# Splitting the mixed embedding rows once per step on all partitions, and projecting them in two halves of the TensorE array

## The edit

The rounded rows and the remainder become two tiles of 128 partitions, written by one ScalarE copy and one VectorE subtraction per step for both groups. The projection becomes four pairs of matmuls over 64 rows: group 0 uses the upper half of the partitions, group 1 the lower. Both groups are projected at one place of the step; the older step's second Gram product stands before it and the odd slot behind it. The shift is prepared for both halves of the partitions.

```diff
-        upair = sb("upair", [P, 2, 512], F32R)
-        ushift = sb("ushift", [P, 2, 512], F32R)
+        u_hi, u_lo = sb("u_hi", [P, 512], F32R), sb("u_lo", [P, 512], F32R)
+        shift_m = sb("shift_m", [P, 512], F32R)
+        shift_w = sb("shift_w", [P, E], F32R)
...
-            def project(s, n, g):
-                pe.wait_ge(a_hi, s * 2 * STEPS + 2 * n + g + 1)
-                pe.wait_ge(d_lo_u, s * 2 * STEPS + 2 * n + g + 1)
+            def project(s, n):
+                pe.wait_ge(a_hi, s * STEPS + n + 1)
                 if after(s, n):
-                    pe.wait_ge(d_t, s * 2 * STEPS + 2 * n + g - 1)
-                pe.matmul(ps_y[g][:, :], wg_hi[:], upair[:, g, :], start=True, stop=False)
-                pe.matmul(ps_y[g][:, :], wg_lo[:], ushift[:, g, :], start=False, stop=True).then_inc(s_y, 1)
+                    pe.wait_ge(d_t, s * 2 * STEPS + 2 * n)
+                half = [slice(DS * g, DS * g + DS) for g in range(2)]
+                for g in range(2):
+                    pe.matmul(ps_y[g][:, :], shift_w[half[g], :], shift_m[half[g], :], start=True, stop=False)
+                for g in range(2):
+                    pe.matmul(ps_y[g][:, :], wg_hi[half[g], :], u_hi[half[g], :], start=False, stop=False)
+                for g in range(2):
+                    pe.matmul(ps_y[g][:, :], wg_lo[half[g], :], u_hi[half[g], :], start=False, stop=False)
+                pe.wait_ge(d_lo_u, s * STEPS + n + 1)
+                for g in range(2):
+                    pe.matmul(ps_y[g][:, :], wg_hi[half[g], :], u_lo[half[g], :], start=False,
+                              stop=True).then_inc(s_y, 1)
...
-                    if last:
-                        project(*last, 0)
-                    run_slot(stage, SLOTS, 2 * n + 1, front, b)
-                    if last:
-                        project(*last, 1)
                     if older:
                         gram_y(*older, 1)
+                    if last:
+                        project(*last)
+                    run_slot(stage, SLOTS, 2 * n + 1, front, b)
...
-            def u_high(s, n, g):
+            def u_high(s, n):
                 act.wait_ge(s_u, s * STEPS + n + 1)
-                nc.scalar.activation(upair[0:DS, g, :], ps_u[DS * g:DS * g + DS, :], ACT.Copy)
-                nc.scalar.activation(ushift[0:DS, g, :], ps_u[DS * g:DS * g + DS, :], ACT.Copy).then_inc(a_hi, 1)
+                nc.scalar.activation(u_hi[:], ps_u[:, :], ACT.Copy).then_inc(a_hi, 1)
...
-            def u_low(s, n, g):
-                dve.wait_ge(a_hi, s * 2 * STEPS + 2 * n + g + 1)
-                V.tensor_tensor(upair[DS:P, g, :], ps_u[DS * g:DS * g + DS, :],
-                                upair[0:DS, g, :].bitcast(F32), ALU.subtract).then_inc(d_lo_u, 1)
+            def u_low(s, n):
+                dve.wait_ge(a_hi, s * STEPS + n + 1)
+                V.tensor_tensor(u_lo[:], ps_u[:, :], u_hi[:].bitcast(F32), ALU.subtract).then_inc(d_lo_u, 1)
...
                     if last:
-                        u_low(*last, 0)
+                        u_low(*last)
                     run_slot(stage, slots, 2 * n, front, b)
                     if now:
                         variance_s(*now)
-                    if last:
-                        u_low(*last, 1)
```

More of the change, by code:

```diff
@@ L434, in mix_features @@
                 else:
-                    pe.wait_ge(a_hi, s * 2 * STEPS + 2 * n)
-                    pe.wait_ge(d_lo_u, s * 2 * STEPS + 2 * n)
+                    pe.wait_ge(a_hi, s * STEPS + n)
+                    pe.wait_ge(d_lo_u, s * STEPS + n)
                 k = n % 4
@@ L776, in steps @@
                     if last:
-                        u_high(*last, 0)
-                        u_high(*last, 1)
+                        u_high(*last)
                     run_slot(stage, slots, 2 * n, front, b)
@@ L860, in _ @@
             link(V.tensor_copy(wg_hi[:], ps_u[:, 0:P]))
[L862 to L872, removed]
+            link(V.tensor_tensor(wg_lo[:], ps_u[:, 0:P], wg_hi[:].bitcast(F32), ALU.subtract))
+            split(link, V, shift_t[:, 0, :], shift_w[:], bsr[:], shift_t[:, 1, :], shift_t[:, 2, :],
+                  rowmask[:, 0:1], rowmask[:, 1:2])
+            link(V.tensor_copy(shift_w[:], shift_t[:, 0, :]))
+            link(V.tensor_copy(shift_t[:, 0, 0:PJ], ps_y[1][:, 0:PJ]))
+            split(link, V, shift_t[:, 0, 0:PJ], shift_m[:, 0:PJ], shift_t[:, 0, 0:PJ], shift_t[:, 1, 0:PJ],
+                  shift_t[:, 2, 0:PJ], rowmask[:, 2:3], rowmask[:, 3:4])
+            link(V.tensor_copy(shift_m[:].rearrange("p (s q) -> p s q", q=PJ),
+                               shift_t[:, 0, 0:PJ].unsqueeze(1).to_broadcast([P, BS, PJ])))
             dve.wait_ge(pp, 3)
@@ L1073, in _, with split @@
             steps(SUPERS, SUPERS - 1)
-def split(link, V, tmp, dst, src, hi, lo, take_hi, take_lo):
-    link(V.tensor_copy(dst, src))
-    link(V.tensor_copy(hi, dst.bitcast(F32)))
+def split(link, V, out, rounded, src, hi, lo, take_hi, take_lo):
+    link(V.tensor_copy(rounded, src))
+    link(V.tensor_copy(hi, rounded.bitcast(F32)))
     link(V.tensor_tensor(lo, src, hi, ALU.subtract))
     link(V.tensor_scalar(hi, hi, take_hi, None, ALU.mult))
-    link(V.scalar_tensor_tensor(dst, lo, take_lo, hi, ALU.mult, ALU.add))
+    link(V.scalar_tensor_tensor(out, lo, take_lo, hi, ALU.mult, ALU.add))
 def constants():
@@ L1147 @@
     rowmask = np.zeros((P, 4), np.float32)
-    rowmask[DS:DS + 4] = [[1, 0, 1, 0], [1, 0, 0, 1], [0, 1, 1, 0], [0, 1, 0, 1]]
+    for half in range(2):
+        rowmask[DS * half:DS * half + 4] = [[1, 0, 1, 0], [1, 0, 0, 1], [0, 1, 1, 0], [0, 1, 0, 1]]
     vectors = {"gs": x["L0_rec_gs"].reshape(P, 1), "gd": x["L0_rec_gd"].reshape(P, 1),
```

## The computation

```python
x = layer_norm(dense_t @ Wd.T, gd, bd)
y = layer_norm(jnp.einsum('bnd,ed->bne', sparse_t, Ws), gs, bs)
y = jnp.einsum('bne,pn->bep', y, Wsi)
y = layer_norm(y, gsi, bsi)
T = jnp.concatenate([x[:, None, :], jnp.swapaxes(y, 1, 2)], axis=1)
Z = jnp.einsum('bnd,bmd->bnm', T, T)
z = layer_norm(Z[:, TRIL_I, TRIL_J] @ Wl.T, gl, bl)[:, :384]
h = jnp.concatenate([z, r_dense_t], axis=1)
h = relu(h @ W_top1 + b_top1)
h = relu(h @ W_top2 + b_top2)
return h @ W_top3
```

## The kernel as it stood

| what | before |
|---|---|
| median time of three runs | 731.7 us |
| the profiled execution: its span | 732.8 us |
| TensorE matmul busy | 599.6 us (82%) |
| ScalarE busy | 586.3 us (80%) |
| VectorE busy | 522.1 us (71%) |
| GpSimd busy | 405.8 us (55%) |
| the chain that ended last | PE 45%, ACT 33%, issue 10%, DVE 9% |
| VectorE subtraction for the remainder (L912) | 128 of 64x512, 689 ns each |

### Profiler output for the unedited kernel

One profiled execution on the slowest core, in us unless ns is written; L12 is line 12 of the kernel. 1 busy time (PEld: TensorE's weight loads), 2 busy tenths in 40 slices (PEclk: granted clock), 3 DMA queues, 4 the chain that ended last, 5 costly groups with the idle time before them and its releaser, 6 DMA issues.

```text
span 732.8 us, 11627 instructions
## 1 busy us (share of the span) xinstructions
PE 599.6 (82%) x3529; PEld 500.8 (68%) x3529; DVE 522.1 (71%) x1114; ACT 586.3 (80%) x1473; POOL 405.8 (55%) x437
## 2 busy tenths in 40 slices
PE   3876756767877998998878989997878989986888
PEld 2655555746766787886766878876667778865666
DVE  3797788765868888686868888675878887771431
ACT  0589889886999889997999889896999899894313
POOL 5777777777777777776757566664756500000000
PEclk9999899997999999999999999999999999995989
DMA  6211113111212111112111111111111100000000
GB/s 203 54 27 26 25 27 98 24 28 26 53 26 56 27 26 26 26 26 56 26 40 34 22 24 23 23 24 48 25 49 23 23 0 1 1 1 0 1 1 0
DMA packets 16069, 22.93 MB, mean 31 GB/s; under 512 B 7265, under 2 KB 7905, under 8 KB 15743
## 3 DMA queue, kind: packets, MB, share of 16 engines
q0 software_dynamic: 13312, 13.66, 9.8%
q1 hardware_dynamic: 2687, 8.41, 3.5%
HBM read 22.03 MB, written 0.01 MB: 30 GB/s over the span
## 4 chain that ended last, share of the span: by engine, by line
PE 45%; ACT 33%; issue 10%; DVE 9%; DMA 1%; SPq 0%; ACTq 0%; DVEq 0%
PE ps_b L532 17%; PE ps_z L462 9%; ACT gram_all L681 7%; ACT upair L656 5%; ACT gram_early L681 5%; ACT ushift L657 4%; PE ps_u L441 4%; PE ps_t L426 3%; PE ps_y L452 3%; DVE var_y L939 3%; ACT std_y L667 2%; PE ps_y L453 2%; ACT embt L645 2%; ACT ysq L663 2%; PE ps_t L418 1%
## 5 line engine op out<-in xcount | busy, mean ns | idle before, releaser
L366 POOL DMA_INDIRECT emb<-in_table,rows_now x416 | 400.7, 963 | 174.2 <-issue 119.0
L681 ACT ACTIVATE gram_all<-ps_z 32x128 f32<-32x128 f32 x416 | 159.7, 384 | 20.0 <-PE ps_z L462 15.0
L462 PE MATMUL ps_z<-tvec 128*128 128x136 f32 x1024 | 148.2, 290 | 11.2 <-ACT gram_all L684 6.1
L462 PEld LDWEIGHTS ps_z<-tvec 128*128 128x128 f32 x1024 | 138.2, 199 | 22.0 <-issue 14.5
L912 DVE TENSOR_TENSOR upair<-ps_u,upair 64x512 fp32r<-64x512 f32 x128 | 88.2, 689 | 14.3 <-issue 6.1
L939 DVE TENSOR_REDUCE var_y<-ysq 128x16 f32<-128x512 f32 x128 | 83.3, 680 | 19.6 <-ACT ysq L663 18.6
L426 PE MATMUL ps_t<-gram,embt 128*128 128x128 f32 x416 | 63.1, 291 | 39.3 <-ACT embt L645 38.6
L452 PE MATMUL ps_y<-upair,wg_hi 128*128 128x512 f32 x128 | 62.5, 489 | 39.1 <-issue 34.9
L946 DVE TENSOR_TENSOR tvec<-ps_y,rstd_y 128x512 f32<-128x512 f32 x128 | 88.5, 692 | 4.4
L426 PEld LDWEIGHTS ps_t<-gram,embt 128*128 128x128 f32 x416 | 55.5, 198 | 48.3 <-ACT embt L645 45.2
L663 ACT ACTIVATE ysq<-ps_y 128x512 f32<-128x512 f32 x128 | 72.2, 597 | 16.3 <-PE ps_y L453 16.2
(11 more groups left out here) (159 smaller groups left out, 968.5 us busy)
## 6 DMA issues: line engine op xcount, KB each, us to landing
emb<-in_table,rows_now POOLq DMA_INDIRECT x416, 2.4
dense<-in_dense SPq DMA_DIRECT2D x8, 512.0 KB
feat<-in_Wl SPq DMA_DIRECT2D x1, 1280.0 KB, 10.3
feat<-in_W SPq DMA_DIRECT2D x1, 1280.0 KB, 5.6
zn<-in_W SPq DMA_DIRECT2D x1, 512.0 KB, 10.9
big<-in_c_big SPq DMA_DIRECT2D x1, 231.0 KB
ids<-in_ids SPq DMA_DIRECT2D x1, 208.0 KB, 2.5
inds<-in_c_inds SPq DMA_DIRECT2D x1, 170.0 KB, 6.9
```

Of the source, the lines that this page charges most:

```text
L366: nc.gpsimd.indirect_dma_start(emb[b][:, i, g, :], None, a["table"], bass.IndirectOffsetOnAxis(ap=rows_now[it][:, g, i:i + 1], axis=0),).t ...
L462: mm = pe.matmul(ps_z[:, t // 2, (t % 2) * TW:(t % 2 + 1) * TW], tv[:, 0:4 * PJ], tv, start=True, stop=True)
L681: nc.scalar.activation(dst[r, 0:PJ, :].rearrange("p q (b t) -> p b t q", b=2), src[r, :, :, PJ * j:PJ * (j + 1)], ACT.Copy)
```

## Forecast, written ahead of the run

No one engine was taken to bound the steady part: ScalarE, TensorE and VectorE pass results in fixed orders. A 2.0 us wait less 0.8 us of stalls, 1.2 us in 64 steps, adds 77 us: 808 us, between 755 and 860.

## Measured

Run time went up by 26.6%.

The changed kernel takes 929.7 us (median of four runs, 924.98 to 934.74) against 733.1 us for the kernel before in the same comparison: 1.266 times as long, 95% interval 1.258 to 1.274. The profiled execution spans 925.9 us, against 732.8 us.

The account below looks back on a forecast made before the run.

Parts of the forecast that it names:

- The wait: TensorE, before the moved second Gram product, stands for ScalarE's copies of the first: 2.0 us per step with signals.
- The stalls that go away: Existing stalls in each step that disappear and pay about 0.8 us of the 2.0 us wait.
- The step it was read from: The one profiled step shown, 10.0 us between first copies of mixed rows; its estimate applied to each of 64 steps.
- ScalarE's saving: Four 64-row copies become one of 128 partitions: 1.75 us less per step, 112 us of busy time in all.
- The halves of the array: Projection's half-array matmul pairs run together; if one after the other, some 50 us more.
- The way to the other side: Gram-copy wait falls into TensorE's idle time; half of 1.75 us per step comes through: 676 us; faster by over 1%: 0.13.

## Afterwards

### Why the prediction was right in its cause and wrong in its size

The main cause is the new order, not the split. The older step's second Gram product now stands ahead of the projection, but it needs the one Gram tile that ScalarE is still emptying; TensorE works in order, so the projection and the odd slot, a piece of the dense network, stand still behind that wait. With this order alone, put into the kernel before, the kernel took 931.1 us, against 929.7 us for the full change; with the split kept and the product put back behind the odd slot it took 716.6 us.

The prediction named this cause and its direction, but forecast 808 us, between 755 and 860 us. Its sum took a wait of 2.0 us per step, less 0.8 us for old stalls that the wait replaces, and so 1.2 us in each of 64 steps, 77 us. Point by point:

- The wait. TensorE's waits for the Gram copies rose from 8.6 to 129.3 us in the profiled executions, 121 us or 1.9 us in each of 64 steps. That term was right.
- The stalls that go away. One old stall did vanish, TensorE's idle time before the projection: 39.1 us before and 0.0 after, 0.6 us per step where 0.8 was taken. Wait less stalls is 82 us, near the 77 us of the sum.
- The step that failed is that the sum ended there. What the wait does to the rest of TensorE's work it put at nothing, without a reason. The runs showed two costs in that place. Matmul busy time rose from 599.6 to 674.2 us, plus 75 us, and TensorE's wait for ScalarE's copy of the turned rows rose from 38.6 to 68.7 us, plus 30 us. The four terms, +121 - 39 + 30 + 75, make 187 of the 193 us by which the span grew.
- The cause of the busy time. The mean granted clock fell from 0.960 to 0.886. In one step it was 1.00 ahead of a wait of 1.95 us and 0.59 in the 3.55 us behind it. After the wait, pairs of the projection took 0.43 us each instead of 0.23 us: for 512 columns that fits the lower of the two levels, 1.2 in place of 2.4 GHz. The Trainium skill, in "TensorE: Matmul & The Clock Gate", section "HAM oscillation — how this bites in real kernels", tells of matmul bursts that run at the lower clock because each follows a wait, there for DMA and longer than most waits here. The trace agrees on the slow matmuls behind a wait, here for another engine's copies. With the wait filled by matmuls whose result is thrown away, the kernel fell from 929.7 to 891.8 us at a clock of 0.935, and the busy time of the other matmuls from 674.2 to 614.1 us: at least 38 us of the loss are the clock's. With the product put back behind the odd slot, the busy time is 612.6 us, so some 62 of the 75 us come with the order and 13 with the split; the order alone, put into the kernel before, adds 60 us (659.3 us).
- The step it was read from. The sum took one step for all 64. That step did grow by 1.2 us, from 10.0 to 11.2 us, but it was one of the mildest: TensorE had stood 1.26 us in it before the second projection, twice the mean, and that stall went. The mean step grew by 3.1 us, from 9.9 to 13.0 us. In a step with transposes in its odd slot the trace shows how the wait for the turned rows comes about. ScalarE copies the odd slot's result before it squares the projection, and behind the squares stand the second Gram copy, the turned rows, their product and the next first product. Each of these waits for the one before it, a closed loop of 13.5 us in one such step, and the copies of the next first product began only at its end.
- ScalarE's saving. It was said to come to 112 us of busy time and to be lost in waits. The copies' busy time fell from 149.9 to 38.1 us, ScalarE's in all by 100 us, and its waits for the projection before the squares rose from 16 to 94 us: right.
- The halves of the array. The prediction took the two matmuls of a pair to run together, and held back 50 us for the case that they don't. They run together: at the full clock a pair of 64-row matmuls starts 0.23 us after the last pair, as a single matmul of 128 rows and as many columns does. The Trainium skill, in "TensorE: Matmul & The Clock Gate", section "Part 3: Packing small matmuls — row/col tiling", says that small matmuls at different tile positions run concurrently in the array; the trace agrees with that 0.23 us.
- The way to the other side. The prediction's strongest case for a faster kernel had the new wait fall into time in which TensorE idles anyway. Ahead of the projection there was only 0.6 us of it per step, for 1.9 us of wait.

The split itself is a gain, of 2.5%, once the product stands behind the odd slot: 0.975 of the kernel before (0.970 to 0.980). It is far less than the 102 us of ScalarE's busy time that this kernel saves. ScalarE then stands 101 us for Gram products, 84 us more than before, and TensorE is busy for 85% of the span, where it was 82%; that TensorE now sets the pace is argued from these figures and was not tested.

### What to carry to other kernels

When instructions of an engine that works in order are moved, look first at what each of them waits for and which work now stands behind that wait. In this kernel the product into a tile that is still being emptied belongs behind the work that can run during the emptying: with the product behind the projection and the odd slot, between them, and ahead of both, the kernel took 716.6, 784.0 (one run) and 929.7 us. A second Gram tile, which would be another way around the wait, was not run. When a wait is priced, follow the loop once round through all engines, in several steps and not in one, and price the matmuls behind it at the lower clock as well. Test an order and a saving of work in separate kernels: here the one hid the other.

### What the runs showed of the hardware

With 65 waits of TensorE for the Gram copies, 2.0 us each in the mean and about one per step of 13 us, the mean granted clock was 0.886, where it had been 0.960; throwaway matmuls in the wait brought it back to 0.935 and made the kernel 38 us faster. Two 64-row matmuls in the two halves of the array cost no more than one of 128 rows: at the full clock, 0.23 us per pair of 512 columns.
